# Expert blocks in plain fp32, with their results written back to token order

### What is the reference?

```python
def _L1_ffn_ref(x, router_w, router_bias, Wu, Wg, Wd, Su, Sg, Sd):
    flat = x.reshape(Bx * Tx, D)                       # 1024 x 256
    logits = flat @ router_w.T                         # 16 experts
    scores = jax.nn.softmax(logits, axis=-1)
    _, topk_idx = jax.lax.top_k(logits + router_bias, TOPK)          # TOPK = 2
    topk_scores = jnp.take_along_axis(scores, topk_idx, axis=-1)
    topk_scores = topk_scores / topk_scores.sum(-1, keepdims=True)
    combine = jnp.einsum('nk,nke->ne', topk_scores, jax.nn.one_hot(topk_idx, N_EXPERTS, dtype=scores.dtype))
    out = jnp.zeros_like(flat)
    for e in range(N_EXPERTS):
        h = jax.nn.silu(flat @ Wu[e]) * (flat @ Wg[e])
        out = out + combine[:, e:e + 1] * (h @ Wd[e])
    for s in range(N_SHARED):
        out = out + jax.nn.silu(flat @ Su[s]) * (flat @ Sg[s]) @ Sd[s]
```

### What was edited?

- Of the weights only the two shared tiles are split; expert tiles are loaded by two large transfers and used as plain fp32. The expert blocks' activations are not split either.
- The expert number of a block is read one block earlier.
- Rows of `x_slots` get two more words, the rank label of the token's first expert and the token number; unused slots are filled with labels that point to rows nobody reads. VectorE works out from them, per block, the row of `y_tokens` for every result.
- GpSimd writes each block's results to these rows by one indexed transfer, and eight ordinary loads fetch them at the end.
- The constants of this stage are loaded before the first mixture's remaining weights, beside the fill of `x_slots`, and no longer after the attention.

```diff
+            sp.dma_start(xs_d.rearrange("(j p) d -> p j d", p=P)[:, :, D:XW], a["empty"]).then_inc(x_zero, 16)
...
-            for k in range(NTILE):
-                expert_tile(k)
+            for k in range(NSH1):
+                sp.dma_start(e_w[:, k, :], a["w1"][k]).then_inc(d_in[0], 16)
+            for n in range(2):
+                sp.dma_start(e_w[:, NSH1 + 8 * n:NSH1 + 8 * n + 8, :], a["w1"][NSH1 + 8 * n:NSH1 + 8 * n + 8].rearrange("k p c -> p k c")).then_inc(d_in[1], 16)
...
-                    sp.wait_ge(y_ev, j - 2)
-                    sp.dma_start(ys_d[(j - 3) * P:(j - 2) * P, :], yb[:, (j - 3) % 4, :]).then_inc(y_out[(j - 3) % 4], 16)
+            for n in range(4):
+                sp.wait_ge(y_out[n], 16 * len(range(n, NBLK, 4)))
+            for q in range(4):
+                for c in range(2):
+                    r0 = c * NB * SEQ + 2 * q * P
+                    sp.dma_start(yg[:, 4 * q + 2 * c:4 * q + 2 * c + 2, :], yt_d[r0:r0 + 2 * P, :].rearrange("(t p) d -> p t d", p=P)).then_inc(yg_in[q], 16)
...
-            for k in range(NTILE):
-                pool.wait_ge(d_in[k % 4], 16 * (k // 4 + 1))
-                pool.tensor_copy(e_hi[:, k, :], e_raw[:, k % 4, :]).then_inc(d_hi, 1)
+            for k in range(NSH1):
+                pool.wait_ge(d_in[0], 16 * NSH1)
+                pool.tensor_copy(sh_hi[:, k, :], e_w[:, k, :]).then_inc(d_hi, 1)
                 pool.wait_ge(d_hi, k + 1)
-                pool.tensor_tensor(e_lo[:, k, :], e_raw[:, k % 4, :], e_hi[:, k, :].bitcast(F32), ALU.subtract).then_inc(d_w, 1)
+                pool.tensor_tensor(sh_lo[:, k, :], e_w[:, k, :], sh_hi[:, k, :].bitcast(F32), ALU.subtract).then_inc(d_w, 1)
...
-            for t in range(NT):
-                for c in range(2):
-                    pool.indirect_dma_start(out=yg[:, 2 * t + c, :], out_offset=None, in_=ys_d,
-                                            in_offset=bass.IndirectOffsetOnAxis(ap=pos_i[:, t, c:c + 1], axis=0)).then_inc(yg_in[t // 2], 16)
+            for j in range(NBLK):
+                pool.wait_ge(yi_rdy, j + 1)
+                pool.wait_ge(y_ev, j + 1)
+                pool.indirect_dma_start(out=yt_d, out_offset=bass.IndirectOffsetOnAxis(ap=y_i[:, j:j + 1], axis=0),
+                                        in_=yb[:, j % 4, :], in_offset=None).then_inc(y_out[j % 4], 16)
...
-                expert[j] = pe.value_load(eb_i[0:1, j:j + 1], min_val=0, max_val=E - 1)
...
-                    mm = mm3(pe, ps[:, 2 + j % 2, 0:2 * P], xbh[:, j % 2, s], xbl[:, j % 2, s], rh, rl, k == 0, k == 1)
+                    mm = pe.matmul(ps[:, 2 + j % 2, 0:2 * P], xbT[:, j % 2, k * P:(k + 1) * P], weights_of(j, slice(k * 2 * P, (k + 1) * 2 * P)),
+                                   start=k == 0, stop=k == KT - 1, skip_group_check=True)
...
-                mm3(pe, ps[:, 6 + j % 2, 0:D], hbh[:, j % 2, :], hbl[:, j % 2, :], rh, rl, True, True).then_inc(Y_rdy, 1)
+                pe.matmul(ps[:, 6 + j % 2, 0:D], hbT[:, j % 2, :], weights_of(j, slice(2 * D, 3 * D)),
+                          start=True, stop=True, skip_group_check=True).then_inc(Y_rdy, 1)
...
+                if 0 < j + 2 < NBLK:
+                    expert_of(j + 2)
...
+            for t in range(NT):
+                act.activation(xe[:, t, 0:D], xn[:, t, :], ACT.Copy).then_inc(xe_rdy, 1)
...
+            def rows_back(j):
+                dve.wait_ge(xb_in[j % XR], 16 * (j // XR + 1))
+                link(dve.tensor_scalar(y_c[:, j:j + 1], xb[:, j % XR, D:D + 1], eb_r[:, j:j + 1], float(NB * SEQ), ALU.not_equal, ALU.mult))
+                dve.tensor_tensor(y_i[:, j:j + 1], y_c[:, j:j + 1], xb[:, j % XR, D + 1:XW], ALU.add).then_inc(yi_rdy, 1)
```

More of the change, by code:

```diff
@@ L67 @@
 XR = 4
+XW = D + 2
+NROW = 2 * NB * SEQ
+NOWHERE = NROW + NBLK * P
 DLA = 4 + 2 * NT
@@ L77, in build @@
     comb_d = nc.dram_tensor("comb_rows", [2, E, NT * P], F32).ap()
-    xs_d = nc.dram_tensor("x_slots", [NBLK * P, D], F32).ap()
-    ys_d = nc.dram_tensor("y_slots", [NBLK * P, D], F32).ap()
+    xs_d = nc.dram_tensor("x_slots", [NBLK * P, XW], F32).ap()
+    yt_d = nc.dram_tensor("y_tokens", [NOWHERE, D], F32).ap()
     with ExitStack() as ctx:
@@ L180, in build @@
                 yg = sbuf(sw, "yg", [P, 2 * NT, D])
-            e_hi = Dt("e_hi", [P, NTILE, WC], F32R)
+            e_w = Dt("e_w", [P, NTILE, WC])
             Dt("gap", [P, 512])
@@ L185, in build @@
             hh_d, hl_d = Dt("hh_d", [P, 2, 512], F32R), Dt("hl_d", [P, 2, 512], F32R)
-            xb = Dt("xb", [P, XR, D])
-            xbh, xbl = Dt("xbh", [P, 2, KT * P], F32R), Dt("xbl", [P, 2, KT * P], F32R)
+            xb = Dt("xb", [P, XR, XW])
+            xbT = Dt("xbT", [P, 2, KT * P])
             sb_, hb = Dt("sb_", [P, 2, P]), Dt("hb", [P, 2, P])
-            hbh, hbl = Dt("hbh", [P, 2, P], F32R), Dt("hbl", [P, 2, P], F32R)
+            hbT = Dt("hbT", [P, 2, P])
             yb = Dt("yb", [P, 4, D])
+            xe = Dt("xe", [P, NT, XW])
             big_d = Dt("big_d", [P, NBLK, E])
             logit_d = Dt("logit_d", [E, NT * P])
-            Dt("gap2", [P, 560])
-            e_lo = Dt("e_lo", [P, NTILE, WC], F32R)
-            e_raw = Dt("e_raw", [P, 4, WC])
+            Dt("gap2", [P, 3 * D + 560 + 256 - 2080 + 700])
+            sh_hi, sh_lo = Dt("sh_hi", [P, NSH1, WC], F32R), Dt("sh_lo", [P, NSH1, WC], F32R)
+            Dt("gap3", [P, 13500])
             gw_raw_d = Dt("gw_raw_d", [P, KT, E])
@@ L213, in build @@
             eb_i = Dt("eb_i", [P, NBLK], I32)
+            eb_r = Dt("eb_r", [P, NBLK])
+            tok = Dt("tok", [P, NT])
+            y_c = Dt("y_c", [P, NBLK])
+            y_i = Dt("y_i", [P, NBLK], I32)
         cTxh, cTxl = (t[:].rearrange("p k n -> p (k n)").rearrange("p (q n) -> p q n", n=512) for t in (xTh, xTl))
@@ L258, in build @@
         x_zero, d_cst, tri_rdy = sem("x_zero"), sem("d_cst"), sem("tri_rdy")
-        d_in = [sem(f"d_in{n}") for n in range(4)]
+        d_in = [sem(f"d_in{n}") for n in range(2)]
         d_hi, d_w = sem("d_hi"), sem("d_w")
@@ L262, in build @@
         slots_out, xb_in = sem("slots_out"), [sem(f"xb_in{n}") for n in range(XR)]
-        xT_rdy, xb_hi, xb_lo, GU_rdy, sl_rdy, hm_rdy, hT_rdy, hb_hi, hb_lo, Y_rdy, y_ev = (
-            sem(n) for n in ("xT_rdy", "xb_hi", "xb_lo", "GU_rdy", "sl_rdy", "hm_rdy", "hT_rdy", "hb_hi", "hb_lo", "Y_rdy", "y_ev"))
+        xT_rdy, xb_ev, GU_rdy, sl_rdy, hm_rdy, hT_rdy, hb_ev, Y_rdy, y_ev = (
+            sem(n) for n in ("xT_rdy", "xb_ev", "GU_rdy", "sl_rdy", "hm_rdy", "hT_rdy", "hb_ev", "Y_rdy", "y_ev"))
         y_out = [sem(f"y_out{n}") for n in range(4)]
         yg_in = [sem(f"yg_in{q}") for q in range(4)]
+        xe_rdy, yi_rdy = sem("xe_rdy"), sem("yi_rdy")
         mix_a, mix_b = sem("mix_a"), sem("mix_b")
@@ L428, in _ @@
                 sp.dma_start(t, s).then_inc(cw_in, 16)
+            for t, s in ((gw_raw_d[:], a["gw1"].rearrange("(k p) n -> p k n", p=P)), (gb_d[:], a["gb1"].rearrange("(o n) -> o n", o=1).broadcast_to([P, E])),
+                         (rev[:], a["rev"]), (tri_d[:], a["tri16"]), (steps[:], a["steps"]), (blk[:], a["blk"]),
+                         (up_raw[:], a["upper"]), (tok[:], a["tok"])):
+                sp.dma_start(t, s).then_inc(d_cst, 16)
+            sp.dma_start(xs_d.rearrange("(j p) d -> p j d", p=P)[:, :, D:XW], a["empty"]).then_inc(x_zero, 16)
             for h in range(2):
@@ L500, in slots_in @@
                     sp.wait_ge(xT_rdy, j - XR + 1)
+                    sp.wait_ge(yi_rdy, j - XR + 1)
                 sp.dma_start(xb[:, j % XR, :], xs_d[j * P:(j + 1) * P, :]).then_inc(xb_in[j % XR], 16)
@@ L504, in _ @@
                 slots_in(j)
[L505 to L508, removed]
-                    sp.wait_ge(y_ev, j - 2)
-                    sp.dma_start(ys_d[(j - 3) * P:(j - 2) * P, :], yb[:, (j - 3) % 4, :]).then_inc(y_out[(j - 3) % 4], 16)
+            for j in range(XR, NBLK):
+                slots_in(j)
+            for n in range(4):
[4 more added lines that the diff above has]
+                    sp.dma_start(yg[:, 4 * q + 2 * c:4 * q + 2 * c + 2, :], yt_d[r0:r0 + 2 * P, :].rearrange("(t p) d -> p t d", p=P)).then_inc(yg_in[q], 16)
             for q in range(4):
@@ L559, in _ @@
                 return
-            pool.wait_ge(d_cst, 16 * 7)
+            pool.wait_ge(d_cst, 16 * 8)
             pool.memset(ones[:].bitcast(F32), 1.0).then_inc(tri_rdy, 1)
             pool.tensor_copy(upper[:], up_raw[:]).then_inc(tri_rdy, 1)
-            for k in range(NTILE):
-                pool.wait_ge(d_in[k % 4], 16 * (k // 4 + 1))
-                pool.tensor_copy(e_hi[:, k, :], e_raw[:, k % 4, :]).then_inc(d_hi, 1)
+            for k in range(NSH1):
+                pool.wait_ge(d_in[0], 16 * NSH1)
+                pool.tensor_copy(sh_hi[:, k, :], e_w[:, k, :]).then_inc(d_hi, 1)
                 pool.wait_ge(d_hi, k + 1)
```

(87 more changed lines are left out.)

### Where does the old version spend its time?

One profiled execution on the slowest core, in us unless ns is written; L12 is line 12 of the kernel. 1 busy time (PEld: TensorE's weight loads), 2 busy tenths in 40 slices (PEclk: granted clock), 3 DMA queues, 4 the chain that ended last, 5 costly groups with the idle time before them and its releaser, 6 DMA issues.

```text
span 869.7 us, 14654 instructions
## 1 busy us (share of the span) xinstructions
PE 710.4 (82%) x5556; PEld 537.7 (62%) x5556; DVE 571.9 (66%) x1077; ACT 395.7 (45%) x555; POOL 156.6 (18%) x126
## 2 busy tenths in 40 slices
PE   4899998996789999999956999999999504858850
PEld 3778787984678888888843444444444302647740
DVE  7765656555866666666664777777777796546633
ACT  2524242433122222223226999999999201234420
POOL 6343434200000000000000000000000498330015
PEclk9999999997999999999986999999999855969995
DMA  6474746429333334333792999968840442134424
GB/s 216 159 226 145 227 158 214 177 85 306 98 90 108 119 92 126 96 115 105 140 161 51 195 147 122 194 89 145 140 61 2 129 136 73 37 107 130 135 85 127
DMA packets 63977, 114.52 MB, mean 132 GB/s; under 512 B 12064, under 2 KB 42272, under 8 KB 62896
## 3 DMA queue, kind: packets, MB, share of 16 engines
q1 hardware_dynamic: 61376, 108.30, 49.4%
q0 software_dynamic: 1536, 4.20, 1.5%
q10 hardware_dynamic: 1008, 1.25, 0.4%
HBM read 78.86 MB, written 31.70 MB: 127 GB/s over the span
## 4 chain that ended last, share of the span: by engine, by line
PE 42%; issue 16%; ACT 16%; POOL 9%; DVE 8%; DMA 6%; SPq 2%; POOLq 0%; ACTq 0%; DVEq 0%
ACT p L1130 13%; PE ps L584 12%; PE ps L585 11%; PE ps L586 11%; POOL e_lo L568 3%; PE ps L837 2%; DMA raw<-in_ctxT 2%; PE ps L819 2%; DMA raw<-in_ctxN 2%; POOL yg L579 2%; POOL cTl L557 2%; POOL e_hi L566 1%; POOL cNl L544 1%; DMA k_lo<-kl 1%; ACT cNh L1029 1%
## 5 line engine op out<-in xcount | busy, mean ns | idle before, releaser
L1130 ACT ACTIVATE p<-ps,kbias 128x1024 f32<-128x1024 f32 (+1 forms) x208 | 208.6, 1425 | 1.3 <-PE ps L819 1.3
L1509 DVE TENSOR_SCALAR p<-p 128x1024 f32<-128x1024 f32 (+1 forms) x208 | 144.1, 693 | 58.0 <-ACT p L1130 56.5
L837 PE MATMUL ps<-p,vsl 128*17 128x256 f32 (+1 forms) x1664 | 113.3, 387 | 0.7 <-DVE p L1509 0.7
L819 PE MATMUL ps<-qst,kst 48*128 48x256 f32 (+1 forms) x832 | 100.0, 329 | 14.4 <-DMA qst<-ql 5.9
L819 PEld LDWEIGHTS ps<-qst,kst 48*128 48x128 f32 (+1 forms) x832 | 61.2, 186 | 75.7 <-ACT p L1130 45.0
L1092 ACT ACTIVATE hh<-h 128x512 fp32r<-128x512 f32 x50 | 31.6, 632 | 138.7 <-DVE h L1441 114.8
L562 POOL MEMSET ones<- 128x128 f32 x1 | 0.2, 206 | 508.2 <-DMA up_raw<-in_upper 508.2
L584 PE MATMUL ps<-xTh,w_hi 128*128 128x512 f32 x200 | 80.0, 400 | 5.2 <-DVE h L1437 4.4
L585 PE MATMUL ps<-xTl,w_hi 128*128 128x512 f32 x200 | 79.3, 397 | 0.0
L586 PE MATMUL ps<-xTh,w_lo 128*128 128x512 f32 x200 | 79.2, 396 | 0.0
L837 PEld LDWEIGHTS ps<-p,vsl 128*17 128x17 f32 (+1 forms) x1664 | 37.7, 97 | 37.6 <-issue 3.9
(11 more groups left out here) (279 smaller groups left out, 1653.6 us busy)
## 6 DMA issues: line engine op xcount, KB each, us to landing
kst<-k_hi SPq DMA_DIRECT2D x64, 200.2 KB, 7.6
w_raw<-in_w SPq DMA_DIRECT2D x25, 384.0 KB, 3.0
v_one<-vst SPq DMA_DIRECT2D x4, 1768.0 KB, 9.2
vsl<-v_one SPq DMA_DIRECT2D x4, 1768.0 KB, 15.7
e_raw<-in_w SPq DMA_DIRECT2D x18, 384.0 KB, 3.0
kst<-k_lo SPq DMA_DIRECT2D x32, 200.2 KB, 8.4
raw<-in_ctxN SPq DMA_DIRECT2D x12, 512.0 KB, 6.0
k_hi<-kh SPq DMA_DIRECT2D x24, 256.0 KB, 2.6
```

The source lines that it names most:

```text
L819: mm = pe.matmul(ps[0:rows, 2 * (x % RING) + t, c * SEQ:(c + 1) * SEQ], kst[r, job % KSL, c, m * P:m * P + rows], qst[r, b, 2 * g + c, :], ...
L837: mm = pe.matmul(ps[32 * j:32 * j + VW, 6 + job % 2, 0:SEQ], vsl[0:rows, b % 2, at_:at_ + VW], p32[0:rows, x % PBUF, (2 * t + c) * SEQ:(2 ...
L1130: act.activation(p32[0:rows, x % PBUF, :], psf[0:rows, bank * 512:bank * 512 + 1024], ACT.Exp, scale=0.25, bias=kbias[0:rows, col:col + 1] ...
L1509: dve.tensor_scalar(t, t, CLO, CHI, ALU.max, ALU.min).then_inc(p_clip, 1)
```

### How fast was the old version?

| what | us |
|---|---|
| median of 3 runs (lowest, highest) | 874.21 (871.08, 874.29) |
| the profiled execution, and its span | 871.58, 869.7 |
| 689 to 736, norms: busy VectorE / GpSimd / TensorE | 43.52 / 45.63 / 7.27 |
| 736 to 751, router: the same | 7.41 / 0.02 / 11.16 |
| 751 to 775.5, rows to slots, shared expert: the same | 11.99 / 16.25 / 14.69 |
| 775.5 to 841, expert blocks: the same | 38.12 / 0.00 / 54.69 |
| 841 to 869.7, gather, mix, store: the same | 7.42 / 15.22 / 0.00 |

### Faster or slower?

Faster: a run takes 3.9% less time than it did.

The changed kernel takes 838.06 us (median of four runs, 834.59 to 839.62), the kernel before 872.64 us beside it on the same chip: ratio 0.9606, 95% interval 0.9556 to 0.9656. The profiled execution of the changed kernel has a span of 837.8 us against 869.7 us, 31.9 us less.

The account below looks back on a forecast made before the run. The path after attention was taken to run through VectorE's normalisations, router, row transfers, 31 expert blocks and the result gather. Gains of 22 + 8 + 11 less 6 of costs gave 35 us, so 839 us; range 824 to 856 us.

Parts of the forecast that it names:

- The main cause: VectorE's 24 operations on 128x256 after attention, slow while GpSimd splits weight tiles: 33.3 to 11.5 us, 22 us gained.
- The expert blocks: 31 expert blocks, about 65.5 us: issue wait mostly hidden, plain fp32 adding 6 us, net minus 8 us.
- Reading it a block ahead should hide most of that: Expert blocks: reading the expert number a block earlier hides most of the 15.9 us issue wait before the first weight load.
- Plain fp32's price: Expert blocks: 0.43 us per plain 256-column product against three passes of about 0.12; 0.2 us a block, 6 us in all.
- The end: After the last block: one indexed write (about 3 us) and ordinary loads (about 8 us) replace sixteen gathers: minus 11 us.
- The costs: Row labels in the router chain plus 1 us; label fill and constants ahead of first feed-forward's weight loads plus 5 us.
- the norms: VectorE's normalisations after attention, where its 128x256 operations were to speed up without GpSimd's splits: 22 us gained.

### Why the prediction came out right

**The main cause.** Forecast: VectorE's 24 operations on 128x256 would fall from 33.3 to 11.5 us, since GpSimd would split 2 weight tiles instead of 18; 22 us. Measured: they fell to 9.2 us, and the stretch they stand in from 52.7 to 27.3 us, 25.5 us of the kernel's 31.9 net. With 16 pairs of cast and subtract put back on GpSimd, into tiles that nobody reads, they took 32.7 us again and the kernel 861.3 us instead of 838. GpSimd itself was not what the path waited for: it then sat idle 17.6 us until VectorE delivered the slot numbers. So VectorE slowed by GpSimd's arithmetic is the main cause, and it is shown. The size was 3 us short because the term took 0.48 us an operation, the length of a single record. Eight in a row overlap, and came to 0.41 and 0.33 us each; a subtraction of the router's weights fell from 1.68 to 0.19 us too. The Trainium skill ("GPSIMD Engine Reference", Key points) says that GpSimd shares its SBUF interfaces with VectorE, and contends with instructions that have two SBUF inputs or run in a 2-port mode. By that rule the trace agrees: operations with two SBUF inputs took 1.44 us beside GpSimd's arithmetic and 0.41 us without it, and the statistics, with one input, 2.71 us for eight either way. The scaling, also with one input, took 1.29 and 0.33 us; whether it ran in a 2-port mode the trace does not show.

**The expert blocks: right sum, wrong step.** The step that failed is "Reading it a block ahead should hide most of that". Forecast: the early read would hide some 14 us of issue wait, plain fp32 would cost 6, net 8 us; measured net 9.9 us. But with the number read in its own block again, the changed kernel took 835.4 us and 1.63 us a block, no more than with the early read; and in the kernel before, the early read alone gave 4 us (866.2 beside 870.5 us), as the wait reappeared one operation on. With fixed experts, so with neither read nor computed addresses, the blocks of three passes took 1.40 instead of 1.96 us. What the wait was made of is the time that TensorE's queue needs for the read and the addresses on top of twelve matmuls. Plain fp32 halves the matmuls and makes each dearer, so the queue keeps ahead of the array: with the read in the same place it ran 0.97 us ahead, against 0.25 us in the kernel before. It is this, and not the early read, that brought the blocks from 1.96 to 1.63 us, so that the sum came near by luck. That the queue's time grows with the number of instructions is argued from these four kernels; the cost of one instruction was not measured by itself.

**Plain fp32's price** was right: forecast 0.43 us for a 256-column product, measured 0.43; forecast 0.2 us a block above the three passes, measured 1.63 against 1.40 us. The Trainium skill ("FP8 and Floating Point Precision", TensorE Precision Notes) gives true fp32 four passes through the array; one fp32r pass of 256 columns took 0.12 us here, so 0.43 us is 3.6 of them, and the trace agrees roughly.

**The end** came out near in size, forecast 11 us, measured 10.3, but two errors cancel in it, which is luck. Sixteen gathers, each 0.96 us on GpSimd with 0.30 us between them, gave way to one indexed write behind the last block (2.41 us to land) and eight ordinary loads (9.1 us from the first issue to the last landing). The forecast set 11 us of write and loads against 22.2 us of gathers, and left out that the last store and the wait behind it, 2.6 us, go too. It also left out the additions. Twelve of the sixteen additions used to run under the gathers; now all sixteen stand behind the first loads. In the kernel before it was 24.8 us from the last block's result copy to the additions behind the last gather (840.41 to 865.24), and 4.5 us from there to the end. Now it is 8.6 us from that copy to the first addition (818.82 to 827.45), 16.2 us less, but 10.4 us from there to the end, 5.9 us more.

```profile
865.24 0.48 DVE L1687 SCALAR_TENSOR_TENSOR resid<-yg,m_w,resid 128x256 f32<-128x256 f32 x1 [3.29 <-DMA yg<-y_slots,pos_i]
```

and in the changed kernel:

```profile
827.45 0.48 DVE L1704 SCALAR_TENSOR_TENSOR resid<-yg,m_w,resid 128x256 f32<-128x256 f32 x1 [8.65 <-DMA yg<-y_tokens]
```

**The costs were too small.** Forecast 1 us in the router and 5 us ahead of the first mixture; measured 0.3 us in the router and, up to the second attention's output, 13.2 us, of which 9.5 lie in the first mixture, 2.3 after it, and 1.3 before any changed instruction runs (the last is the difference of two executions, not of two kernels). The term forgot the zero fill: its rows became 1,032 bytes apart, and it landed in 21 instead of 14 us even with nothing new ahead of it. With the 8-byte labels moved away the stretch was 5.5 us shorter, with the constants moved too another 1.4 us, which is within what one kernel varies there.

The gains were forecast 3.5 us too small in the norms, 2 us too small in the blocks and 0.7 us too large at the end, and the costs 7.7 us too small. So 35 us were forecast and the two traces differ by 31.9 us. That the median, 838.06 us, fell within 1 us of the 839 forecast is in part luck.

### What carries over to other kernels?

- Ask of each arithmetic instruction on GpSimd what VectorE does meanwhile. Here 45 us of splits, behind which GpSimd sat idle for 15 us, cost the critical path 25 us. Compare the duration of one VectorE shape in two stretches, one with GpSimd at work and one without; the page's busy shares hide it, as the slowed engine looks well used.
- An issue wait ahead of a matmul isn't yet the latency of the instruction before it. Move that instruction: if the wait follows, suspect that the queue has too much to do. Fewer instructions then can help where an earlier read doesn't, as here, even if each is dearer for the array.
- A fill or load that "nobody waits for" still stands ahead of others on its queue; price it by what is issued behind it, and count a changed row pitch as a change of the transfer.

### What did the runs show of the hardware that was not expected?

- A DRAM fill by two transfers of 1,984 KB in 512-byte pieces landed in 14.1 us (their median) with rows 1,024 bytes apart, and in 21.3 us with rows 1,032 bytes apart.
- VectorE's two-input operations and GpSimd's fell into step: eight of 128x256 took 11.5 us, one for each GpSimd instruction, taking 1.04 us beside a cast and 2.02 us beside a subtraction. That is 1.44 us on average, about half of a GpSimd pair with its gaps (705.90 to 708.80 us, 2.90 us). GpSimd's own subtraction took 1.86 instead of 1.80 us. Nearly all the loss was VectorE's.
- TensorE's queue: 1.96 us a block with the number read beside its use, 1.89 with it read early, 1.40 without read and computed addresses, with the same twelve matmuls. The read itself took 0.37 us.
